# A routed FFN behind gated cross attention: the first 14 tiles placed piece by piece, and later tiles turned by VectorE

**Trace summary.** How to read it: one execution, slowest core, us unless ns; L and a number is a source line. 1 busy time by engine, 2 the same in 40 slices (tenths; PEclk the granted TensorE clock), 3 DMA queues, 4 the chain that set the end, 5 groups by cost and what they waited for, 6 DMA issues and landing times.

```text
span 572.4 us, 10197 instructions
## 1 busy us (share of the span) xinstructions
PE 515.1 (90%) x3432; PEld 334.3 (58%) x3433; DVE 343.3 (60%) x1141; ACT 359.6 (63%) x349; POOL 110.3 (19%) x96
## 2 busy tenths in 40 slices
PE   7887969667699979989979999999999999999993
PEld 5422323102254534545535555787999999999992
DVE  4589998899875799995799985474111111111110
ACT  1878999999988999999999997231111111111110
POOL 2000000050001152201262000144322222222222
PEclk9689989879889999999999999999999999999998
DMA  4100970045413046233246533359756666656541
GB/s 131 38 0 20 370 283 0 1 152 186 157 68 89 11 143 204 56 121 102 75 145 184 166 105 103 92 164 279 219 179 182 182 186 181 181 180 184 174 102 18
DMA packets 32831, 77.47 MB, mean 135 GB/s; under 512 B 4471, under 2 KB 25591, under 8 KB 26647
## 3 DMA queue, kind: packets, MB, share of 16 engines
q1 hardware_dynamic: 24848, 67.22, 34.6%
q0 software_dynamic: 7344, 9.72, 9.1%
q10 hardware_dynamic: 599, 0.02, 0.1%
HBM read 60.65 MB, written 16.29 MB: 134 GB/s over the span
## 4 chain that ended last, share of the span: by engine, by line
PE 59%; ACT 24%; DVE 10%; DMA 3%; issue 2%; SPq 2%; POOL 1%; POOLq 0%; DVEq 0%
PE h_ps L715 21%; PE y_bank L727 19%; PE rho L680 13%; ACT hbuf L568 12%; ACT hbuf L574 9%; DVE hbuf L886 5%; PE misc L660 3%; PE xsT_bank L669 2%; PE xsT_bank L703 1%; DMA w_st<-in_w 1%; ACT hgT L597 1%; DMA hgT<-in_x 1%; SPq L371 1%; DMA out<-y_sb,meta 1%; ACT L597 1%
## 5 line engine op out<-in xcount | busy, mean ns | idle before, releaser
L568 ACT ACTIVATE hbuf<-hbuf 128x2048 f32<-128x2048 f32 (+3 forms) x160 | 232.2, 1500 | 23.5 <-DVE hbuf L886 23.1
L886 DVE TENSOR_SCALAR hbuf<-featT,txtb 128x512 f32<-128x512 f32 x490 | 202.8, 481 | 24.0 <-PE rho L680 22.8
L680 PE MATMUL rho<-hbuf,wpad 128*32 128x512 f32 x1232 | 171.1, 633 | 37.8 <-ACT hbuf L574 23.2
L715 PEld LDWEIGHTS h_ps<-xsT,w_st 128*128 128x128 f32 x1280 | 150.5, 193 | 28.4 <-issue 26.3
L715 PE MATMUL h_ps<-xsT,w_st 128*128 128x128 f32 x1280 | 156.5, 279 | 2.0 <-issue 1.4
L727 PE MATMUL y_bank<-w_sb,hgT 128*128 x640 | 149.7, 384 | 1.7 <-DVE y_sb L1058 1.7
L597 ACT ACTIVATE hgT<-h_ps 128x1024 f32<-128x1024 f32 x40 | 40.8, 1020 | 162.4 <-PE h_ps L715 162.3
L727 PEld LDWEIGHTS y_bank<-w_sb,hgT 128*128 128x128 f32 x640 | 117.3, 190 | 36.3 <-issue 22.5
L512 POOL DMA_INDIRECT out<-y_sb,meta x40 | 65.3, 1631 | 301.1 <-DVE y_sb L1058 164.4
L680 PEld LDWEIGHTS rho<-hbuf,wpad 128*32 128x32 f32 x1232 | 29.3, 111 | 122.4 <-ACT hbuf L574 52.0
L574 ACT ACTIVATE hbuf<-featT,txtb 128x512 f32<-128x512 f32 x126 | 83.2, 707 | 0.0
(11 more groups left out here) (131 smaller groups left out, 185.4 us busy)
## 6 DMA issues: line engine op xcount, KB each, us to landing
w_st<-in_w SPq DMA_DIRECT2D x40, 1024.0 KB, 4.9
w_sb<-in_w SPq DMA_DIRECT2D x8, 1024.0 KB, 14.5
xs<-row_scratch SPq DMA_DIRECT2D x40, 132.5 KB, 4.6
row_scratch<-pad SPq DMA_DIRECT2D x33, 132.5 KB, 20.7
x_res<-in_x SPq DMA_DIRECT2D x4, 512.0 KB, 5.9
out<-x_res SPq DMA_DIRECT2D x4, 512.0 KB, 3.8
hgT<-in_x SPq DMA_DIRECT2D x3, 512.0 KB, 4.0
out<-y_sb,meta POOLq DMA_INDIRECT x40, 6.3
```

What stands on the lines that cost most here:

```text
L568: ins = s.activation(h, h, ACT.Tanh)
L680: ins = t.matmul(rho[q % 2][32 * j:32 * j + 32, :], wpad[:, c, 31 - r:63 - r], hbuf[:, k % HB, j, :], start=(k == 0), stop=(last and c == ...
L715: ins = t.matmul(h_ps[:, k * P:(k + 1) * P], w1_st[:, par, c, k * P:(k + 1) * P], xsT[:, c, :], start=(c == 0), stop=(c == DC - 1))
L886: ins = v.tensor_scalar(hbuf[:, k % HB, j:j + 1, :], featT[:, c, q:q + 1, :], txtb[:, c, bb, CG * r + j:CG * r + j + 1], None, ALU.add)
```

**Timings so far.**

- Median of 3 runs: 571.24 us (570.67 to 574.21)
- The profiled execution: 574.44 us, its span from first to last instruction 572.4 us
- Mean granted TensorE clock: 0.965 of full speed
- TensorE busy (matmul): 515.1 us, 90%
- TensorE weight load: 334.3 us, 58%
- VectorE busy: 343.3 us, 60%
- ScalarE busy: 359.6 us, 63%
- GpSimd busy: 110.3 us, 19%
- HBM over the span: 134 GB/s

**Task.**

```python
# cross attention: tanh of every (token, context) pair, 256 wide
txt_proj = einsum('btd,de->bte', textual_features, Ws)
feat_proj = einsum('bfd,de->bfe', layernorm(x), W)
h = tanh(txt_proj[:, None] + feat_proj[:, :, None] + b)
att = softmax(einsum('bftd,d->bft', h, w[:, 0]) + mask)
w_s, b_s = tanh(txt_h @ Wcw.T + bcw), tanh(txt_h @ Wcb.T + bcb)   # txt_h = att @ text
x = x + tanh(g_xattn) * (w_s * layernorm(x) + b_s)
# experts: top 2 of 8 by softmax(router), each D=256 -> H=1024 -> 256
for eid in range(8):
    h = gelu(x2_flat @ w1[eid].T); y = h @ w2[eid].T
    out = out + w[:, None] * y
x = x + tanh(g_ffn) * out                                          # x2 = layernorm(x)
```

**Modification.**

- `xsT` gets two places, by the tile's parity. TensorE may turn tile i+1 while up(i) has not run.
- Every piece of the first 14 tiles gets a place of its own: tables `UP2` and `DOWN2` for the second halves, and all others written out. For instance down(0) goes from blocks 69 and 71 to 60 and 63, up(6) from 108 and 110 to 105 and 108, down(8) from 133 and 135 to 127 and 130, gelu(8) from 128 to 126, turn(11) from 139 to 134, turn(5) from 98 to 94, up(13) from 157 and 159 to 153 and 159.
- `gate_projections` goes from block 2 to block 9 on TensorE and from block 4 to block 15 on VectorE.
- In the third settling GpSimd does add(6) ahead of `root(2)`, not behind it.
- Tiles 18 to 39 are no longer turned by TensorE. VectorE turns them with 16 transposes of 32 partitions by 2x32 elements each, straight from `xs` to `xsT`, and in the steady loop for the tile two ahead: y_out(i-1), x_out(i+2) instead of x_out(i+1), y_out(i-1). Tiles 14 to 17 are turned as before.

```diff
-        xsT = sb("xsT", [P, DC, P])
+        xsT = sb("xsT", [P, 2, DC, P])
...
-        UP = (57, 65, 73, 81, 89, 101, 108, 115, 122, 129, 136, 143, 150, 157)
+        UP = (56, 65, 71, 81, 87, 102, 105, 116, 121, 126, 133, 140, 148, 153)
+        UP2 = (57, 67, 73, 84, 90, 103, 108, 119, 123, 129, 134, 140, 149, 159)
-        TURN = (54,) + tuple(u + 3 for u in UP[:4]) + (98,) + tuple(u + 3 for u in UP[5:])
-        DOWN = tuple(u + 4 for u in UP[1:5]) + (97,) + tuple(u + 4 for u in UP[6:] + (157,))
-        GELU = tuple(u + 6 - (u == 115) for u in UP)
-        XOUT = tuple(t + 4 for t in TURN)
-        YOUT = tuple(d + 7 for d in DOWN)
+        TURN = (55, 58, 67, 74, 84, 94, 103, 109, 119, 125, 130, 134, 145, 151)
+        DOWN = (60, 71, 81, 88, 97, 110, 119, 124, 127, 136, 142, 150)
+        DOWN2 = (63, 76, 83, 96, 99, 113, 120, 125, 130, 137, 144, 151)
+        GELU = (60, 71, 79, 87, 96, 106, 116, 121, 126, 133, 140, 148, 154)
+        XOUT = (60, 68, 72, 84, 89, 104, 108, 119, 123, 130, 134, 141, 149, 156)
+        YOUT = (74, 82, 91, 101, 113, 122, 124, 130, 134, 144, 152)
...
+            add(6, 2)
             root(2)
-            add(6, 2)
...
-                    if q == 0 and k == 2:
+                    if q == 0 and k == 9:
                         gate_projections()
...
             def x_out(i, slot4, count=None):
+                if count is None:
...
+                else:
+                    dve.wait_ge(xs_in[slot4], 16 * count)
+                    dve.wait_ge(h_ps_ok, i - 1)
+                    for b in range(0, P, SQ):
+                        for d in range(0, P, SQ):
+                            ins = v.transpose(xsT[d:d + SQ, slot4 % 2, :, b:b + SQ],
+                                              xs[b:b + SQ, slot4, 0:D].rearrange("p (c k) -> p c k", c=DC)[:, :, d:d + SQ])
+                    ins.then_inc(xsT_ok, 1)
...
-                        if k == 4:
+                        if k == 15:
                             gate_projections()
...
                 for u in range(1, 5):
-                    x_out(SURE + 1 + u + 4 * n, (SURE + 1 + u) % 4)
                     y_out(SURE - 1 + u + 4 * n, (SURE - 1 + u) % 4)
+                    x_out(SURE + 2 + u + 4 * n, (SURE + 2 + u) % 4, n + (SURE + 2 + u) // 4 + 1)
```

More of the change, by code:

```diff
@@ L299, in flamingo_moe @@
                  8: ("place",), 11: ("ranks",), 13: ("table",), 22: ("x1",)}
-        UP = (57, 65, 73, 81, 89, 101, 108, 115, 122, 129, 136, 143, 150, 157)
+        UP = (56, 65, 71, 81, 87, 102, 105, 116, 121, 126, 133, 140, 148, 153)
+        UP2 = (57, 67, 73, 84, 90, 103, 108, 119, 123, 129, 134, 140, 149, 159)
         EARLY = len(UP)
-        TURN = (54,) + tuple(u + 3 for u in UP[:4]) + (98,) + tuple(u + 3 for u in UP[5:])
-        DOWN = tuple(u + 4 for u in UP[1:5]) + (97,) + tuple(u + 4 for u in UP[6:] + (157,))
-        GELU = tuple(u + 6 - (u == 115) for u in UP)
-        XOUT = tuple(t + 4 for t in TURN)
-        YOUT = tuple(d + 7 for d in DOWN)
+        TURN = (55, 58, 67, 74, 84, 94, 103, 109, 119, 125, 130, 134, 145, 151)
[4 more added lines that the diff above has]
+        YOUT = (74, 82, 91, 101, 113, 122, 124, 130, 134, 144, 152)
         LAST = NQ * NBLK
         PE_TILE = {}
-        for name, places in (("up0", UP), ("up1", tuple(u + 2 for u in UP)), ("turn", TURN),
-                             ("down0", DOWN), ("down1", tuple(d + 2 for d in DOWN))):
+        for name, places in (("up0", UP), ("up1", UP2), ("turn", TURN),
+                             ("down0", DOWN), ("down1", DOWN2)):
             for i, g in enumerate(places):
@@ L336, in flamingo_moe @@
         LOOP_END = SURE + 1 + 4 * QUADS
+        SQ = 32
         block = ctx.enter_context(nc.Block())
@@ L715, in up @@
                         ins = t.matmul(h_ps[:, k * P:(k + 1) * P],
-                                       w1_st[:, par, c, k * P:(k + 1) * P], xsT[:, c, :],
+                                       w1_st[:, par, c, k * P:(k + 1) * P], xsT[:, par, c, :],
                                        start=(c == 0), stop=(c == DC - 1))
@@ L764, in quarter, with step @@
                         settle(PE_S[k], q - 1)
-            def step(i, slot4, count, following, turned=None, late=lambda: None):
+            def step(i, slot4, count, turned=None, late=lambda: None):
                 par = slot4 % 2
@@ L770, in step @@
                 up(i, par, count, 1)
-                if following:
+                if turned:
                     turn_x(i + 1, (slot4 + 1) % 4, turned)
@@ L789, in _ @@
             turn_x(14, 2, 4)
[L790 to L793, removed]
+            step(14, 2, 8, 4)
+            step(15, 3, 8, 5, late=lambda: settle("count", NQ - 1))
+            step(16, 0, 9, 5)
+            for i in range(17, SURE + 1):
+                step(i, i % 4, i // 2 + 1)
             with pe.Fori(0, QUADS) as n:
                 for u in range(1, 5):
-                    step(SURE + u + 4 * n, (SURE + u) % 4, 2 * n + (SURE + u) // 2 + 1, True,
-                         n + (SURE + u + 1) // 4 + 1)
+                    step(SURE + u + 4 * n, (SURE + u) % 4, 2 * n + (SURE + u) // 2 + 1)
             for i in range(LOOP_END, NT):
-                step(i, i % 4, i // 2 + 1, i < NT - 1, (i + 1) // 4 + 1)
+                step(i, i % 4, i // 2 + 1)
             e = expert(NT - 1)
@@ L1040, in table, with x_out @@
                     tlink(v.tensor_tensor(worked[:], worked[:], taken[:, E:2 * E], ALU.add))
-            def x_out(i, slot4):
-                dve.wait_ge(xsT_ps_ok, i + 1)
-                v.tensor_copy(xsT[:].rearrange("p c k -> p (c k)"), xsT_ps).then_inc(xsT_ok, 1)
+            def x_out(i, slot4, count=None):
+                if count is None:
+                    dve.wait_ge(xsT_ps_ok, i + 1)
+                    v.tensor_copy(xsT[:, slot4 % 2].rearrange("p c k -> p (c k)"), xsT_ps).then_inc(xsT_ok, 1)
+                else:
[6 more added lines that the diff above has]
+                    ins.then_inc(xsT_ok, 1)
                 if not (isinstance(i, int) and i < 4):
@@ L1112, in _ @@
             y_out(15, 3)
-            x_out(18, 2)
+            x_out(18, 2, 5)
             y_out(16, 0)
-            x_out(19, 3)
+            x_out(19, 3, 5)
             y_out(17, 1)
-            x_out(20, 0)
+            x_out(20, 0, 6)
             y_out(18, 2)
+            x_out(21, 1, 6)
             with dve.Fori(0, QUADS) as n:
                 for u in range(1, 5):
-                    x_out(SURE + 1 + u + 4 * n, (SURE + 1 + u) % 4)
                     y_out(SURE - 1 + u + 4 * n, (SURE - 1 + u) % 4)
+                    x_out(SURE + 2 + u + 4 * n, (SURE + 2 + u) % 4, n + (SURE + 2 + u) // 4 + 1)
             for i in range(LOOP_END, NT):
-                if i < NT - 1:
-                    x_out(i + 1, (i + 1) % 4)
                 y_out(i - 1, (i - 1) % 4)
+                if i < NT - 2:
+                    x_out(i + 2, (i + 2) % 4, (i + 2) // 4 + 1)
             y_out(NT - 1, (NT - 1) % 4)
```

**Estimate beforehand.** Bounds: hand-offs in quarter 0, ScalarE in quarters 1 and 2, TensorE in quarter 3 and, by weight loads, the tail, with a settling chain between. 3.9 + 8.0 + 4.8 = 16.7 us gave 554.5 us, range 550 to 562.5.

**After the run.** Run time went down by 3.0%.

The changed kernel takes 554.75 us (median of 4 runs, 554.05 to 555.24); the kernel before took 571.92 (4 runs, 570.67 to 574.21) beside it. The ratio is 0.9702, with a 95% interval of 0.966 to 0.9745: 17.2 us less by the medians. A second time, on the chip of the last experiments, it took 553.84 (6 runs) and the ratio was 0.9690 (0.9641 to 0.9739).

What follows compares the result with a forecast made beforehand.

Steps and rivals of the forecast that it cites:

- Term A: Start, quarter 0: moving the gate projections removes VectorE's 6.07 us and ScalarE's 4.03 us waits; 3.9 us, bounds 2.1 to 4.5.
- Terms B and C: Attention, quarters 1 to 3: new tables move TensorE's work into its idle time; 8.0 us together, bounds 0 to 11.5.
- The walk: Block-by-block reckoning of the attention with piece lengths from the profile: 3.1 us in quarter 1, 5.8 in quarters 2 and 3.
- down(8) step: Quarter 3: the stretch from block 129 to 159 loses half an up and half a down of TensorE's work, 3.9 us.
- down(0) step: Quarter 1: down(0) behind blocks 60 and 63 fills TensorE's idle 3.07 us near 150; block 80 starts 3.1 us earlier.
- Ups behind the gelu they need: Attention: up(9) to up(12) stand right behind the 1.0 us gelu they need; most cost nothing, TensorE trailing by 2 to 5.
- Row loads: turn(11), moved to block 134 at about 308.6: its rows land at about 307.8, 0.8 us margin, nothing in the sum.
- Rival 3: Tile 11's rows still land at 313.1, so TensorE stops 4.5 us; time 559.0, chance 0.08.
- Term D: Later tiles: TensorE saves 0.22 us per turn and 0.44 at turn 19; 4.8 us, period 7.03, bounds 2.0 to 4.9.
- the limit of 0.38: Later tiles: VectorE's 16 transposes per tile stay hidden up to 0.38 us each; 0.2 each was assumed.
- rival 4: VectorE becomes the bound of the tail at 0.484 us a transpose, losing 29 us; time 588, chance 0.04.
- rival 2: Tail: the adds' own 7.25 us pace holds it, so the later tiles gain 2.0 us, not 4.8; time 557.3, chance 0.12.

Runs made afterwards that it cites:

- turns_only: The kernel before with only tiles 18 to 39 turned by VectorE two ahead, with two places of xsT: 566.48 us, ratio 0.9916.
- down8_back: The changed kernel with down(8) back at blocks 133 and 135 and y_out(8) at 140: 557.19 us, ratio 0.9749 to the kernel before.
- after_again: The changed kernel, unchanged, run and profiled a second time: 553.84 us, ratio 0.9690 to the kernel before.
- gates_back: The changed kernel with the gate projections back at blocks 2 and 4: 557.46 us, ratio 0.9729 to the kernel before.
- tile19_pe: The changed kernel with tile 19 turned by TensorE, behind down(17): 555.58 us, ratio 0.9691 to the kernel before.

**Why the prediction was right, step by step.**

554.5 was forecast and 554.75 measured, from 16.7 us against 17.2. It is closer than its terms deserve, and that is luck.

**What bounds it.** Right for all four stages; each was moved by the part aimed at it.

**Term A, 3.9.** The mechanism is right: both waits went (ScalarE's block 6 ends at 31.26, walked 31.3; in other profiles with the new place it ends between 30.5 and 31.5, so the last tenths are chance). Its size is 3.4 between the means of 5 and 9 profiles, and 2.3 to 3.3 at equal time at the low clock. The first pair alone would have shown 5.8, of which the low clock in the first 30 us of the one profile before is a part.

**Terms B and C, 8.0.** Measured 10.4 (263.3 to 252.9), and 8.2 against turns_only, where the low clock near 150 was shorter. The step that failed is the cut from the walked 8.9 to 8.0 for new stops: there are next to none, ScalarE waits for sums 1.7 us in all. The walk itself was 1.5 short. By stages: blocks 40 to 79 gain 1.6 to 3.8 (walked 3.1), blocks 80 to 119 1.5 to 2.5 (walked 1.4), and from block 120 on 5.15 (walked 3.9 for the moved work and some 0.5 of the 1.9 for the start ahead). I hadn't named the low clock of 153.8 to 160.6 as a cost beside the idle 3.07 us; the 3.3 us by which it is longer there than in turns_only make about 2 us of the 10.4. The down(8) step was right in kind, and 3.25 for 3.9 in size. The down(0) step was wrong in kind for quarter 1: with down(0) and down(1) back, the wait of 3.07 us stays away (1.28 is the longest) and quarter 1 loses 0.5 us, not 3.1; 1.5 more are lost in quarter 2.

**Ups behind the gelu they need.** Costed at nothing, rightly: TensorE waits 0.4 us in all of quarter 3. In quarter 2 one up does stop for a gelu in the kernel after, 1.36 us at 196.41, and half an up then takes 3.55 us at the low clock; but blocks 80 to 119 take 82.82 there and 82.83 in down8_back, whose clock stays high, so it costs nothing.

**Row loads.** The rows of tile 11 are asked for at 293.37 with the turn at 299.41, no wait. It went as the prediction said: the weights of tile 10 wait for gelu(8), which starts at 276.89 where it started at 293.17, and the padding behind them starts at 279.19 where it started at 295.47. Rival 3 falls, with 1.5 us of margin by the median landing of 4.5.

**Term D, 4.8.** 4.15 for 19 tiles, 0.22 each, as the row said. A transpose starts every 0.25 us and not 0.2, so 16 take 3.97. That stays hidden, as the limit of 0.38 said, and 24 do too but for 0.04 us a tile. The tight place was named: tile 19. Its price, 1.1 us in the profile after, 1.3 in turns_only and none in after_again, was left out of the sum, so by the stages D is 2.9 to 4.3 and not 4.8 (turns_only's times give 4.8, with an interval of 2.3 to 7.2). Here TensorE is the bound and VectorE idle, and giving VectorE 3.97 us to save 0.22 was right. The Trainium skill ("VectorE: DVE Perf Modes", Rules for kernel authors) advises TensorE for a 128x128 turn where PSUM will do as a target. This case differs: the turn was moved off TensorE and 4.15 us were saved over 19 tiles.

**Rivals.** In rival 4, 20 x 1.5 is 30 and not 29, so its time is 589; nothing else hangs on it. The transposes don't quite end before the add is issued, as rival 2 has it: in the kernel after they run to 509.99 and an add is issued at 509.69. No harm is seen, since with 24 and 32 transposes the add's issue lies almost wholly beside them and still takes 1.55 us.

**The sum.** A 0.5 or more too high, B and C 2.4 too low (0.2 against turns_only), D 0.5 to 1.9 too high. These cancel.

**What to carry to other kernels.**

An engine that costs eighteen times as much for a piece is the right place for it if it has the idle time and the other is the bound; count the free time per round first (here 7.03 - 1.05 = 5.98 us, enough for 24 of these transposes). Where two engines take turns as the bound, move the pieces from the stretch where an engine is full into the one where it waits, and count the work on either side of one block. And compare stages over several profiles before a term is believed: one pair here showed 5.8 us for a move worth about 3.

**What the runs showed of the hardware.**

- TensorE's granted clock fell to half (1.2 GHz) at a wait of 3.07 us (within it in two profiles, at its end in one, 1.1 us behind it in one), for 6.8 us in three profiles and 3.5 in another. At waits of 2.1 us before tile 18 (gates_back, tile19_pe) it fell as well, for 3.4 us; at waits of 0.6 to 1.7 us before tiles 18 to 20 it didn't. A long wait isn't needed: in the kernel after it also fell at 196.2, where TensorE had waited 1.24 and 1.36 us on either side of a block. Half an up took 3.78 us at 1.2 GHz and 2.05 at 2.4. The Trainium skill ("TensorE: Matmul & The Clock Gate", Part 1: The HAM clock gate) says that activity releases the throttle and idleness brings it back; the waits of 3.07 and 2.1 us agree with it.
- A transpose of 32 partitions by 64 elements on VectorE takes 0.236 us and one starts every 0.248 us, about what a 128x64 operation takes (0.225). An indirect DMA that GpSimd issues beside these transposes takes 1.55 us to issue, as without them.
- The chain of adds sets no pace of its own here: 7.25 us an add when TensorE took 7.25 us a tile, 7.02 at 7.03, 8.94 at 8.94. In the kernels before and after most adds wait for the one before to land; with 24 and 32 transposes they wait for VectorE, and land in 3.8 us and not in 6.2. That a weight load beside the add is what stretches its landing is likely, and not shown.
